# Layer 0 attention: the order of ScalarE's work inside a pair of heads, and which engines copy and split

### Which function is being tuned?

```python
x = _layernorm(x + _L0_attn_ref(x, Wq, Wk, Wv, Wo))   # x: (8, 256, 512)
x = _layernorm(x + _L0_ffn_ref(x, W_base, b_base, W_router, b_router, lora_A, lora_B))
# then the attention (32 heads of 128) and the feed-forward part of layer 1

# in _L0_attn_ref, after the rotation of xq and xk:
scores = jnp.einsum('bqhd,bkhd->bhqk', xq, xk) / math.sqrt(HEAD_DIM)
scores = jnp.where(causal[None, None], scores, -jnp.inf)
probs = jax.nn.softmax(scores.astype(jnp.float32), axis=-1).astype(xq.dtype)
out = jnp.einsum('bhqk,bkhd->bqhd', probs, xv).reshape(b, s, N_HEADS * HEAD_DIM)
return out @ Wo
```

### What was edited?

ScalarE takes the exponentials of pair i+1 at the head of iteration i, before the copies and evictions of that iteration. The copy of the turned weights is cut in two: head 0 by ScalarE, head 1 by VectorE (a new `turned` at the head of its iteration), each with its own semaphore, and TensorE's `turn` signals after each head. GpSimd writes the values into V and makes the high part of x, both by a multiplication with one, where ScalarE had copied. GpSimd's `add_bias` also waits until both halves of the batch's first layer norm are done.

```diff
--- before.py
+++ after.py
@@ -57,7 +57,7 @@
         Lr = sb("Lr", [P, KT, P + E])
         b_base, b_router, invk = sb("b_base", [P, D]), sb("b_router", [P, E]), sb("invk", [P, E])
         cos, sin = sb("cos", [P, TT, HD]), sb("sin", [P, TT, HD])
-        ident_r, mhalf = sb("ident_r", [P, P], F32R), sb("mhalf", [P, 1])
+        ident_r, mhalf, one = sb("ident_r", [P, P], F32R), sb("mhalf", [P, 1]), sb("one", [P, 1])
         xT32, xT, X = rows[:, 0:KT * S].rearrange("p (k t) -> p k t", k=KT), pair("xT", [P, KT, S]), sb("X", [P, TT, D])
         rq, tq = (rows[:, KT * S + i * H * HD:KT * S + (i + 1) * H * HD].rearrange("p (h d) -> p h d", h=H) for i in range(2))
         rk, tk, v32 = sb("rk", [P, TT, G, HD]), sb("tk", [P, TT, G, HD]), sb("v32", [P, TT, G, HD])
@@ -93,8 +93,8 @@
             sem("q_hi"), sem("q_lo"), sem("k_hi"), sem("k_lo"), sem("q_turned"), sem("k_turned"))
         qt_done, k_set, v_set, s_done, masked = (
             sem("qt_done"), sem("k_set"), sem("v_set"), sem("s_done"), sem("masked"))
-        exp_done, p_turned, pT_done, pv_done, ot_done = (
-            sem("exp_done"), sem("p_turned"), sem("pT_done"), sem("pv_done"), sem("ot_done"))
+        exp_done, p_turned, pT0_done, pT1_done, pv_done, ot_done = (
+            sem("exp_done"), sem("p_turned"), sem("pT0_done"), sem("pT1_done"), sem("pv_done"), sem("ot_done"))
         o_turned, rinv_done, o_out, oT_turned, oT_hi, oT_lo = (
             sem("o_turned"), sem("rinv_done"), sem("o_out"), sem("oT_turned"), sem("oT_hi"), sem("oT_lo"))
         r_done, added, stats_done, aggr_done, veps_done, rstd_done = (
@@ -304,20 +304,19 @@
 
                 N, st = NP * n + i, i % 2
                 wait(pe, exp_done, 4 * N + 4)
-                wait(pe, pT_done, N)
                 for h in range(2):
+                    wait(pe, (pT0_done, pT1_done)[h], N)
                     pe.transpose(bank[:, TB + h, 0:P], p[:, st, h, 2 * P:3 * P], ident[:])
                     pe.transpose(bank[:, TB + h, P:S], p[:, st, h, 0:P], ident[:])
-                for h in range(2):
-                    mm = pe.transpose(bank[:, TB + h, S:S + P], p[:, st, h, P:2 * P], ident[:])
-                mm.then_inc(p_turned, 1)
+                    pe.transpose(bank[:, TB + h, S:S + P], p[:, st, h, P:2 * P], ident[:]).then_inc(p_turned, 1)
 
             def weigh(n, i):
 
                 if i % 2 == 0:
                     return
                 N, g = NP * n + i, i // 2
-                wait(pe, pT_done, N + 1)
+                wait(pe, pT0_done, N + 1)
+                wait(pe, pT1_done, N + 1)
                 if i == 1:
                     wait(pe, v_set, n + 1)
                 wait(pe, o_out, G * n + g)
@@ -589,12 +588,6 @@
                 v = bank[:, F1, :].rearrange("p (t c) -> p t c", t=TT)[:, :, KW:]
                 act.activation(v32[:].rearrange("p t g d -> p t (g d)"), v, ACT.Copy).then_inc(v_staged, 1)
 
-            def set_values(n):
-
-                wait(act, v_staged, n + 1)
-                wait(act, pv_done, NP * n)
-                act.activation(V[:, :, :, 0:HD], v32[:], ACT.Copy).then_inc(v_set, 1)
-
             def queries_turned(n, k, t):
                 wait(act, q_turned, 8 * n + QI[k, t] + 1)
                 wait(act, s_done, NP * n - NP + 4 * k + 4 if not (isinstance(n, int) and n == 0) else 0)
@@ -618,9 +611,9 @@
             def turned(n, i):
 
                 N, st = NP * n + i, i % 2
-                wait(act, p_turned, N + 1)
+                wait(act, p_turned, 2 * N + 1)
                 wait(act, pv_done, N - 1)
-                act.activation(pT[:, st], bank[:, TB:TB + 2, 0:3 * P], ACT.Copy).then_inc(pT_done, 1)
+                act.activation(pT[:, st, 0], bank[:, TB, 0:3 * P], ACT.Copy).then_inc(pT0_done, 1)
 
             def group(n, g):
                 wait(act, pv_done, NP * n + 2 * g + 2)
@@ -650,11 +643,6 @@
             def outputs_high(m, t):
                 high(OT[0], oT_turned, 2 * m + 1 + t, oT_hi, F2, t, [(r_done, 2 * m)])
 
-            def split_next(n):
-
-                if not (isinstance(n, int) and n + 1 >= B):
-                    split_x(n + 1)
-
             def split_late(i):
 
                 dst, src = ((Wo[0][:], raw[:, :, 0:D]), (Wb[0][:], raw[:, :, 0:D]), (Lb[0][:], raw[:, 0, 0:D]))[i]
@@ -665,6 +653,10 @@
 
                 m, n, first = b - 1, b + 1, isinstance(b, int) and b == 0
                 for i in range(NP):
+                    if i + 1 < NP:
+                        exponentials(b, i + 1)
+                    elif heads:
+                        exponentials(n, i + 1 - NP)
                     if i == 13:
                         if heads:
                             queries_turned(n, 0, 1)
@@ -672,8 +664,6 @@
                         group(b, i // 2 - 1)
                     if i == 0 and not first:
                         group(m, G - 1)
-                    if i == 0:
-                        set_values(b)
                     if i == 0:
                         queries_turned(b, 3, 1)
                     if i == 6:
@@ -691,10 +681,6 @@
                     if i == 7:
                         if heads:
                             keys_turned(n, 0, 0)
-                    if i + 1 < NP:
-                        exponentials(b, i + 1)
-                    elif heads:
-                        exponentials(n, i + 1 - NP)
                     if i == 0:
                         if tails:
                             outputs_high(m, 0)
@@ -722,8 +708,6 @@
                         if heads:
                             keys_turned(n, 0, 1)
                     if i == 11:
-                        if heads:
-                            split_next(n)
                         if tails:
                             weighted(m)
                     if i == 12:
@@ -811,7 +794,7 @@
 
                 N, st = NP * n + i, i % 2
                 wait(dve, s_done, N + 1)
-                wait(dve, p_turned, N - 1)
+                wait(dve, p_turned, 2 * N - 2)
                 wait(dve, gate_passed, N)
                 dve.memset(gate[:, 0:1], 0.0).then_inc(gate_passed, 1)
                 for j in range(4):
@@ -821,6 +804,13 @@
                     else:
                         t, src, msk = p[:, st, h, 2 * P:], bank[:, SB + h, S:S + P], mask[:, P:S]
                     dve.tensor_tensor_reduce(t, src, msk, -SCALE, BIG, ALU.add, ALU.min, nmax[:, st, j:j + 1]).then_inc(masked, 1)
+
+            def turned(n, i):
+
+                N, st = NP * n + i, i % 2
+                wait(dve, p_turned, 2 * N + 2)
+                wait(dve, pv_done, N - 1)
+                dve.tensor_scalar(pT[:, st, 1], bank[:, TB + 1, 0:3 * P], 1.0, None, ALU.mult).then_inc(pT1_done, 1)
 
             def group(n, g):
@@ -924,6 +914,7 @@
 
                 m, n, first = b - 1, b + 1, isinstance(b, int) and b == 0
                 for i in range(NP):
+                    turned(b, i)
                     if i + 2 < NP:
                         mask_scores(b, i + 2)
                     elif heads:
@@ -1037,7 +1028,7 @@
                 wait(dve, w_hi, kt + 1)
                 dve.tensor_tensor(Wqkv[1][:, kt], raw[:, kt], Wqkv[0][:, kt].bitcast(F32), ALU.subtract).then_inc(w_lo, 1)
             wait(dve, dve_zeroed, 1)
-            wait(dve, zeroed, 2)
+            wait(dve, zeroed, 3)
             wait(dve, consts_in, 16 * 3)
             stack_queries, stack_keys = stackers(dve)
             prologue(0)
@@ -1056,10 +1047,20 @@
         def _(pool):
             def split_x(n):
 
+                wait(pool, xt_in, 16 * n + 16)
+                wait(pool, q_done, 2 * n)
+                wait(pool, kv_done, n)
+                pool.tensor_tensor(xT[0][:], xT32[:], one[:].unsqueeze(2).to_broadcast([P, KT, S]), ALU.mult).then_inc(xs_hi, 1)
                 wait(pool, xs_hi, n + 1)
                 pool.tensor_tensor(xT[1][:], xT32[:], xT[0][:].bitcast(F32), ALU.subtract).then_inc(xs_lo, 1)
 
             stack_queries, stack_keys = stackers(pool)
+
+            def set_values(n):
+
+                wait(pool, v_staged, n + 1)
+                wait(pool, pv_done, NP * n)
+                pool.tensor_tensor(V[:, :, :, 0:HD], v32[:], one[:].unsqueeze(2).unsqueeze(3).to_broadcast([P, TT, G, HD]), ALU.mult).then_inc(v_set, 1)
 
             def rescale(m, k, t):
@@ -1077,6 +1078,7 @@
             def add_bias(m, t):
 
                 wait(pool, x1_turned, 2 * m + 1 + t)
+                wait(pool, normed, 4 * m + 2)
                 pool.tensor_tensor(X[:, t], X[:, t], b_base[:], ALU.add).then_inc(b_added, 1)
 
             def split_next(n):
@@ -1096,6 +1098,7 @@
                 m, n, first = b - 1, b + 1, isinstance(b, int) and b == 0
                 for i in range(NP):
                     if i == 0:
+                        set_values(b)
                         if heads:
                             stack_queries(n, 0)
                     if i == 3:
@@ -1153,9 +1156,10 @@
 
```

(5 more changed lines are left out.)

### What does the profiler show before the change?

The page is one execution under the profiler, slowest core; times in us unless marked ns, Lnnn a source line. Parts: engine busy times, 40 slices in busy tenths (PEclk is TensorE's granted clock), DMA queues, the critical chain, the costliest instruction groups (busy, mean ns, idle before and its releaser), DMA issues. The chain is left out here.

```text
span 2304.0 us, 45076 instructions
## 1 busy us (share of the span) xinstructions
PE 2171.8 (94%) x14656; PEld 1901.4 (83%) x14656; DVE 1531.6 (66%) x4834; ACT 1100.5 (48%) x2782; POOL 792.3 (34%) x620
## 2 busy tenths in 40 slices
PE   5799888998699999999999999999999998999998
PEld 4577666676599999999999999999999997788886
DVE  5466555665477777877777777777777886433336
ACT  4877666777144444444444444444445343223222
POOL 1544422441233443533434434434435333111011
PEclk7899998999799999999999999999999999999999
DMA  2110111101430000000100000000000000000001
GB/s 87 56 36 13 46 46 46 37 13 71 162 153 0 19 28 0 18 27 0 46 0 18 27 0 18 27 0 18 27 0 18 0 0 28 19 27 27 18 18 73
DMA packets 19847, 73.17 MB, mean 32 GB/s; under 512 B 2624, under 2 KB 3136, under 8 KB 17600
## 3 DMA queue, kind: packets, MB, share of 16 engines
q1 hardware_dynamic: 19776, 72.36, 8.8%
HBM read 55.57 MB, written 16.78 MB: 31 GB/s over the span
## 5 line engine op out<-in xcount | busy, mean ns | idle before, releaser
L1439 ACT ACTIVATE a_q_hi<-kept_rows 128x512 fp32r<-128x512 f32 x128 | 81.2, 634 | 403.4 <-POOL kept_rows L1241 401.2
L823 DVE CUSTOM_DVE_ANT_0 l_p<-l_bank,kept_mask 128x256 f32<-128x256 f32 (+1 forms) x512 | 151.9, 353 | 177.5 <-PE l_bank L312 95.0
L1426 ACT ACTIVATE kept_rows<-kept_rows,a_nmax 128x128 f32<-128x128 f32 (+1 forms) x512 | 226.9, 445 | 65.4 <-DVE a_nmax L1513 64.0
L24 PE MATMUL a_bank<-a_XT_hi,a_Wq_hi 128*128 (+1 forms) x896 | 253.6, 283 | 0.0
L25 PE MATMUL a_bank<-a_XT_lo,a_Wq_hi 128*128 (+1 forms) x896 | 253.6, 283 | 0.0
L26 PE MATMUL a_bank<-a_XT_hi,a_Wq_lo 128*128 (+1 forms) x896 | 253.6, 283 | 0.0
L1241 POOL TENSOR_TENSOR kept_rows<-kept_rows,a_tmp 128x512 f32<-128x512 f32 x127 | 164.4, 1294 | 191.8 <-DVE a_tmp L1533 191.8
L24 PE MATMUL a_bank<-a_Wo_hi,a_o_hi 128*128 128x512 f32 x512 | 205.5, 401 | 1.1 <-DVE a_o_lo L1491 1.1
L1639 POOL TENSOR_TENSOR a_k<-a_k,a_tmp 128x256 f32<-128x256 f32 x64 | 47.2, 738 | 452.5 <-DVE a_tmp L1533 452.5
L26 PE MATMUL a_bank<-a_Wo_hi,a_o_lo 128*128 128x512 f32 x512 | 199.8, 390 | 0.0
L25 PE MATMUL a_bank<-a_Wo_lo,a_o_hi 128*128 128x512 f32 x512 | 199.5, 390 | 0.0
(11 more groups left out here) (268 smaller groups left out, 6581.3 us busy)
## 6 DMA issues: line engine op xcount, KB each, us to landing
kept_stage<-w_attn SPq DMA_DIRECT2D x7, 1536.0 KB, 6.0
kept_stage<-w_attn SPq DMA_DIRECT2D x8, 1024.0 KB, 4.8
kept_raw<-w_ffn SPq DMA_DIRECT2D x8, 513.0 KB, 3.5
kept_rows<-xT SPq DMA_DIRECT2D x8, 512.0 KB, 5.4
l_X<-x SPq DMA_DIRECT2D x8, 512.0 KB, 3.9
x<-l_X SPq DMA_DIRECT2D x16, 256.0 KB, 2.0
x2T_hi<-kept_stage SPq DMA_DIRECT2D x8, 512.0 KB, 4.3
x2T_lo<-kept_stage SPq DMA_DIRECT2D x8, 512.0 KB, 5.1
```

Of the source, the lines that this page charges most:

```text
L24: pe.matmul(out, w[0], x[0], start=first, stop=False)
L823: dve.tensor_tensor_reduce(t, src, msk, -SCALE, BIG, ALU.add, ALU.min, nmax[:, st, j:j + 1]).then_inc(masked, 1)
L1426: act.activation(t, t, ACT.Exp, bias=nmax[:, j:j + 1], scale=-1.0, accum_out=rsum[:, j:j + 1]).then_inc(exp_done, 1)
```

### What were the times without the change?

| what | value |
|---|---|
| time, median of 3 runs | 2305.97 us (2303.47 to 2307.88) |
| the profiled execution: time, span | 2305.83 us, 2304.0 us |
| busy over the span: TensorE, VectorE, ScalarE, GpSimd | 94%, 66%, 48%, 34% |
| 250 to 420 us (170 us of layer 0): TensorE, VectorE, ScalarE, GpSimd busy | 152.60, 98.38, 116.72, 69.05 us |
| granted TensorE clock, 250 to 420 us | 0.93 |
| exponentials of layer 0 (line 616) | 512 instructions, 189.7 us, mean 446 ns |
| copy of both heads' turned weights (line 623) | 128 instructions, 104.0 us, mean 812 ns |
| mask and maximum (line 823) | 512 instructions, 151.9 us, mean 353 ns |

### Faster or slower?

New time over old: 1.0089, so slower.

The kernel after took 2326.72 us (2324.57 to 2328.25, 4 runs) against 2306.57 us (2303.47 to 2307.88, 4 runs) before: a ratio of 1.0089, 95% interval 1.0071 to 1.0106. It is slower by 20 us; 2290 us was forecast, with a range of 2270 to 2308 us.

What follows compares the result with a forecast made beforehand. Layer 0 was taken as bound by in-order TensorE, with only its stops to be won: 16 + 3 + 4 - 7 - 3 = 13 us, plus perhaps 3 us from the clock, giving 2290 us, range 2270 to 2308.

Steps and rivals of the forecast that it cites:

- 3 us for the first: VectorE's 16 new copies of about 0.4 us per batch: TensorE waits where VectorE is behind, 3 us lost.
- 7 us for the second: Sparsemax beside GpSimd's high split: one more VectorE step can be held up, half charged, 7 us lost over 6 batches.
- gains of 23 us: TensorE's waits in layer 0: 16 us back for exponentials, 3 for the key copy, 4 for the layer norm.
- 3 us for the clock: Granted clock: somewhat steadier, which may add 3 us to the gain.
- The exponentials first: Layer 0: exponentials ahead of the copy cut the chain, winning some 16 of TensorE's 20.7 us wait.
- The layer norm: Second normalisation runs without GpSimd's bias addition beside it: about 0.7 us in each of 6 batches, 4 us won.
- one more step can be held up, of which I charge half: Sparsemax: the high split fills GpSimd's idle gap, about as long as the low one (2.38 us); 7 us over 6 batches.
- the two-split case: Sparsemax held up by both splits, 4.8 us in 6 batches, VectorE late behind: 2314 us; chance of slower 0.13.
- the 3 us that I counted for it: Key copy, still behind the exponentials of pair 1 in the new order: 3 us won of TensorE's 11.7 us wait.

### Why was the prediction wrong?

**The main cause.** The change lost time by two side effects, neither of them the cost of a copy or a split in itself. With VectorE's loop written out as straight code, every operation left where the change puts it, the kernel took 2295.87 us instead of 2326.72 us; with GpSimd's split of x merely held until the sparsemax was done it took 2300.74 us; with both 2268.37 us. So some 31 us went to a loop body that VectorE had to load anew at each jump back, and 26 us to the two halves of GpSimd's split of x, which ran beside the sparsemax. Against them stood a gain of 38 us, and the balance is the 20 us by which the kernel got slower. The prediction charged 3 us for the first and 7 us for the second, against gains of 23 us and 3 us for the clock: those two charges are the steps that failed. With either cause removed the time would have been inside the forecast range (2270 to 2308 us).

**The exponentials first: the mechanism was right, and the size about right.** I expected 16 us back of TensorE's wait for exponentials. The whole wait went, 25.4 us over layer 0, so the cut chain was the right mechanism. But TensorE now waits 11.5 us for the copied weights, for which it waited 4.3 us, so 18 us of waiting are won. The forecast left this second wait out.

**The layer norm: the step was right, the gain did not come.** I expected 4 us because the second normalisation would no longer run beside GpSimd's bias addition. It now takes 0.54 us where it took 1.27 us, and TensorE's wait for the first norm fell from 14.8 to 8.4 us. But the waits for the second norm grew: for both norms together TensorE waited 18.0 us before and 18.5 us in the run with both causes removed. That was not foreseen, and no run shows why the second wait came.

**The sparsemax: the mechanism was right, the term was mis-sized.** I charged 7 us, for half a held-up step of 2.38 us per batch. Both splits held one step each: two 16-element steps took 1.82 and 2.00 us instead of 0.17 us in the typical batch, and the wait went from 3.1 to 25.6 us. The failed step is "one more step can be held up, of which I charge half". The steps follow each other closely and each waits for the one before, so in five batches each of the two splits caught one of them: 1.82 us of the high split's 1.89, 2.00 us of the low split's 2.37. With the split held until the sparsemax was done, 17.3 us of the wait went. The other 5.2 us of the rise came from the stacking before the splits, which holds up a step in six batches now and held it in four before; the sum had nothing for that. The prediction named the two-split case as the way to the other side (2314 us, at 4.8 us a batch) and rated it too low; that the wait measured 4.8 us in five batches is in part luck, since a share of it is the stacking's. It also left out what follows the stall: the granted clock fell to 0.50 for some 4 us of full work, which is the likely source of the 8.7 us by which the 26.0 us exceed the 17.3 us. On the hold-up, the Trainium skill, in SBUF — State Buffer, SBUF: two separate sides, has VectorE and GpSimd share one pair of ports that the first taker keeps for its whole instruction; a VectorE operation takes part if it has two SBUF inputs or runs in a two-port mode. The traces agree: the held steps end within 0.05 us of the end of the GpSimd operation, while masks that read PSUM keep their 0.42 us and a reduction of one 16-element input its 0.17 us beside it, by the recorded times. One of the held steps has a single SBUF input; whether it ran in a two-port mode no trace here shows.

**The copies on VectorE: the wrong kind of cost.** I charged 3 us for VectorE being late now and then. The copy takes 554 ns, not 0.4 us, but that is not what hurt: with the copies back on ScalarE the kernel took 2292.44 us, and with the copies left on VectorE but its loop written out 2295.87 us, so that having them on VectorE rather than on ScalarE costs at most a few us (3.4 us between the medians, but the ratios to before, 0.9947 and 0.995, agree within their intervals). What cost 31 us was that VectorE then stalled twice at each of its 4 jumps back, 1.8 and 3.2 us on average, in front of the attention output for which TensorE waits: 4 waits of 4.6 us on average, 18.5 us in all (19.1 us less the 0.6 us that stayed in straight code). The other 12 us fit the granted clock of 0.50 behind these waits. Nothing in the sum looked at the number of instructions in a loop. The profile before had a sign of it that the prediction did not use: ScalarE standing 13.3 and 5.8 us on "issue" (idle, with nothing to wait for) at its own three jumps back. The key-copy wait of 11.7 us, which I left almost whole because the new order puts exponentials in front of the copy, came from there: with nothing but the high split taken off ScalarE in the kernel before it was 1.4 us, and after the change 0.8 us. So the 3 us that I counted for it, for want of the right cause, should have been 10.9. The change thus took the reload off ScalarE, which is part of the 38 us gained, and put it on VectorE. The Trainium skill, in Runtime: NRT & Kernel Launch, Instruction fetch mechanics, says that an engine prefetches its code in sequence and that a taken branch to code outside its small window must wait for a DMA fetch. The traces agree: no stall with the shorter loop body (29 packets in the instruction queue), stalls with the longer one (51), none in straight code (38). What length is the limit these runs do not show.

**The clock.** I added 3 us for a steadier clock. The two new kinds of idle stretch undid that: the mean granted clock was 0.972 after and 0.973 before, and 0.982 with both causes removed.

**What stays open.** How the 38 us divide between the cut chain, the shorter ScalarE loop and the rest was not measured. That the shorter loop is a large part is likely: when only the high split was moved to GpSimd in the kernel before, the two waits behind ScalarE's stalls fell by 15.3 us and the time rose by only 2.7 us, although the wait for the sparsemax rose by 18.5 us. The half clock behind a wait is read from the traces and was not isolated, so the 8.7 and 12 us put down to it are argued. The DMA share was 0.91 to 1.03 while VectorE's instructions were on their way (472 to 476 us); whether the stores and loads of the boundary lengthen the reload was not tried. Nor were the value copy on GpSimd and the new wait of the bias addition run alone.

### What carries over to other kernels?

Before an operation is moved to an engine that runs a loop, look for idle time marked "issue" at the head of the loops on every engine: one operation more or less per iteration can bring or remove a reload at each jump back (here 5.0 us on VectorE, 6.4 us on ScalarE), and straight code for that engine tells whether it is so. The entry alone is no proof: VectorE's masks had 73.5 us of it before and 80.6 us with only the high split moved, without a reload of its own; the packets of the instruction queue and a halt between instructions whose inputs were ready told the two apart. Before GpSimd is given work in an idle gap, look at which short VectorE steps on SBUF operands run in that gap and who waits for them; starting the split behind the sparsemax was worth 26 us here. When experiments undo one part, check in the trace that the overlap is gone too, since an earlier partner may slide into the same place.

### What was not expected of the hardware?

- VectorE can stall for want of instructions in the middle of one mask operation's pair of records: 3.18 us between the 128x256 mask (0.42 us) and its 0.08 us read-out.
- The reload went with small differences of a loop body: one operation and its waits fewer per batch on ScalarE took its stalls from 19.1 us (13.3 + 5.8) to none, and the queue's packets from 43 to 28.
- A multiplication by a broadcast one of 128x1024 took GpSimd 1.89 us, less than its 2.37 us for the subtraction of two such tiles.
- A 16-element VectorE operation took up to 2.26 us beside GpSimd, 13 times its 174 ns, while a reduction of 16 elements, between two such steps, kept its 0.17 us beside the same GpSimd operation.
